# Two-layer adapter kernel: index tables in two loads, a changed warm-up and order of the side work, one kept transfer, M1's identity by VectorE

**Trace summary.** The page is one execution under the profiler, slowest core; times in us unless marked ns, Lnnn a source line. Parts: engine busy times, 40 slices in busy tenths (PEclk is TensorE's granted clock), DMA queues, the critical chain, the costliest instruction groups (busy, mean ns, idle before and its releaser), DMA issues.

```text
span 159.2 us, 3984 instructions
## 1 busy us (share of the span) xinstructions
PE 152.6 (96%) x1566; PEld 134.8 (85%) x1566; DVE 113.7 (71%) x315; ACT 68.3 (43%) x154; POOL 48.2 (30%) x50
## 2 busy tenths in 40 slices
PE   6999899999999799999999999999999999999992
PEld 6987687787787587888998999989999989999991
DVE  0698383789999983895756786768776687765663
ACT  0589754999798444333422203221142202211120
POOL 1350432111469492333333323314332033300000
PEclk9999999999999999999999999999999999999999
DMA  4973999982201600000250111711011110111105
GB/s 140 325 234 116 274 278 391 399 347 78 70 0 25 247 0 4 0 0 0 45 222 0 68 66 33 296 70 66 13 53 70 66 54 16 66 70 66 66 0 198
DMA packets 8369, 18.03 MB, mean 113 GB/s; under 512 B 1176, under 2 KB 1952, under 8 KB 7840
## 3 DMA queue, kind: packets, MB, share of 16 engines
q1 hardware_dynamic: 7616, 16.98, 31.0%
q10 hardware_dynamic: 736, 0.81, 1.5%
HBM read 13.58 MB, written 4.21 MB: 112 GB/s over the span
## 4 chain that ended last, share of the span: by engine, by line
PE 85%; DMA 3%; DVE 3%; POOL 2%; ACT 2%; SPq 1%; issue 1%; POOLq 0%; DVEq 0%; ACTq 0%
PE bank L997 36%; PE bank L967 8%; PE bank L882 7%; PE bank L825 6%; PE bank L840 6%; PE bank L916 5%; PE bank L853 4%; PE bank L921 4%; DMA mid<-kept_rows 2%; PE bank L892 2%; PE bank L787 2%; ACT hact L373 1%; PE bank L903 1%; PE bank L808 1%; DMA kept_rows<-kept 1%; POOL gm L283 1%
## 5 line engine op out<-in xcount | busy, mean ns | idle before, releaser
L456 ACT ACTIVATE g<-top 128x1 f32<-128x1 f32 x16 | 4.7, 295 | 55.7 <-DVE top L713 55.7
L373 ACT ACTIVATE hact<-bank,h_bias 128x512 f32<-128x512 f32 x32 | 20.3, 692 | 2.5 <-PE bank L825 2.3
L997 PE MATMUL bank<-mxh,x1h 128*128 128x392 f32 (+1 forms) x64 | 20.6, 322 | 0.0
L997 PE MATMUL bank<-mxh,wb_h 128*128 128x392 f32 (+1 forms) x64 | 20.6, 322 | 0.0
L840 PEld LDWEIGHTS bank<-small,hact 128*64 128x64 f32 x512 | 16.2, 138 | 4.6 <-issue 4.0
L997 PE MATMUL bank<-mxl,x1h 128*128 128x392 f32 (+1 forms) x64 | 19.9, 311 | 0.0
L997 PE MATMUL bank<-mxl,wb_h 128*128 128x392 f32 (+1 forms) x64 | 19.9, 311 | 0.0
L997 PE MATMUL bank<-mxh,wb_l 128*128 128x392 f32 (+1 forms) x64 | 19.9, 311 | 0.0
L997 PE MATMUL bank<-mxh,x1l 128*128 128x392 f32 (+1 forms) x64 | 19.9, 311 | 0.0
L290 POOL TENSOR_TENSOR wb_l<-w_nat,wb_h 128x512 fp32r<-128x512 f32 x8 | 10.2, 1281 | 29.2 <-ACT wb_h L390 29.2
L840 PE MATMUL bank<-small,hact 128*64 128x64 f32 x512 | 18.4, 225 | 0.0
(11 more groups left out here) (133 smaller groups left out, 339.0 us busy)
## 6 DMA issues: line engine op xcount, KB each, us to landing
xn<-in_x SPq DMA_DIRECT2D x15, 256.0 KB, 4.3
out<-wbase SPq DMA_DIRECT2D x15, 256.0 KB, 2.0
xt<-in_x_t SPq DMA_DIRECT2D x2, 1024.0 KB, 6.5
w_nat<-in_x_t SPq DMA_DIRECT2D x2, 1024.0 KB, 5.0
wbase<-in_W_base SPq DMA_DIRECT2D x4, 256.0 KB, 5.6
w_nat<-in_W SPq DMA_DIRECT2D x4, 256.0 KB, 6.2
mid<-kept_rows SPq DMA_DIRECT2D x4, 136.0 KB, 3.4
xt<-in_dft SPq DMA_DIRECT2D x1, 512.0 KB, 5.1
```

The costliest lines, as they stand in the source:

```text
L373: a.activation(hact[:, t % 3, j, :], bank_a[t % 2][j][:, :], ACT.Gelu, bias=h_bias[:, 2 * t + j:2 * t + j + 1]).then_inc(h_ready, 1)
L997: last = mm(slots[t % 3][h][:, 0:(NX0, NX1)[h]], lhs[grp % 2][:, k, n * P:(n + 1) * P], rhs[:, k, half_x[h]], start=(k == 0 and part == 0) ...
```

**Old kernel.**

| what | value |
|---|---|
| median time, 3 runs | 161.87 us |
| the profiled execution's own time | 161.49 us |
| its span in the profile | 159.2 us |
| TensorE busy | 152.6 us, 96% |
| VectorE busy | 113.7 us, 71% |
| ScalarE busy | 68.3 us, 43% |
| GpSimd busy | 48.2 us, 30% |
| chain that ended last, by engine | PE 85%, DMA 3%, DVE 3%, POOL 2%, ACT 2% |
| granted TensorE clock | 1.00 |

**Task.**

```python
# layer 0: a conditioner by session id, then routed LoRA experts (top 2 of 4)
xm = x * cmask                                  # channels under _lenS
h  = gelu(einsum('bct,bch->bht', xm, W_sess[ids]) + b_sess[ids])
y  = (einsum('bht,hs->bst', h, W2) + b2) * tmask
gates = softmax over the top 2 of (y @ Wr.T)
x1 = x + 4 * sum_e gates_e * ((y @ A_e.T) @ B_e.T)
# layer 1: a base product and routed LoRA (top 2 of 8, plus 5 for the language's expert), then a decoder
z  = x1 @ W.T + 2 * sum_e gate_e * ((x1 @ A_e.T) @ B_e.T)
u  = z @ W_base.T + b_base + 0.5 * sum_e irfft(decoded_e(z))
out = x1 + u
```

**Change tried.**

- The index tables come in two loads: what the selects need first, the rest (time limits, token ids, lane and side tables) second, with a semaphore of their own. W_sess is now the first load on ScalarE's queue, the first x tile the second.
- Warm-up is 13 identity products instead of 16, and 2 instead of 4 stand before the first layer product.
- Gathers 3 and 4 follow tiles 5 and 6 (before: 6 and 8). The decoder's DFT product follows tile 3 (before: 4), its four base products tiles 8 to 11 (before: 9 to 12), with the side work of the other engines moved with them.
- The kept rows are read back in one transfer instead of four.
- M1's identity is no longer added by a product of TensorE at the head of each block; VectorE adds it to the finished sum in its bank, ahead of ScalarE's high part, and the float32r copy of the identity is gone.
- The second half of the last store is issued on ScalarE's queue.

The diff, without the declarations of semaphores and the host's packing of the index table in its new order:

```diff
@@ -34,7 +34,7 @@
     NX0, NX1 = L1C + OA, D - OA
     half_x = (slice(0, NX0), slice(NX0, NX))
     LANG_BIAS, SCALE0, SCALE1, NEG = 5.0, 4.0, 2.0, -3.0e38
-    WARM_UP, KEEP_WARM = 16, 4
+    WARM_UP, KEEP_WARM = 13, 2
     SETS = ((0, 2), (2, 4), (4, 8), (8, 12), (12, 16))
     FOLD = D // 2
     EARLY = 2 * GT
@@ -54,17 +54,17 @@
         bank = [ctx.enter_context(nc.psum_tensor(f"bank{k}", [P, 512], fp32)) for k in range(8)]
 
         ident = sb("ident", [P, P])
-        ident_r = sb("ident_r", [P, P], f32r)
         table = sb("table", [P, 2])
 
-        N_ID = 3 * NB + NT
-        widths = (C, 1, 1, 2, NC, E0, E1, 2, 2, 2, 2)
-        id_b = sb("id_b", [P, N_ID + sum(widths)], i32)
-        sess_b, lens_b, seq_b = (id_b[:, k * NB:(k + 1) * NB] for k in range(3))
-        sess_tok = id_b[:, 3 * NB:N_ID]
-        starts = [N_ID + sum(widths[:k]) for k in range(len(widths))]
-        delta, p_col, in_quad, quad_no, t_col, rev0, lane1, pair, pair_low, enc_side, g_side = (
-            id_b[:, a:a + n].bitcast(fp32) for a, n in zip(starts, widths))
+        FIRST_ID = 2 * NB + C + 4
+        widths = (C, 1, 1, 2, NB, NT, NC, E0, E1, 2, 2, 2, 2)
+        N_ID = 2 * NB + sum(widths)
+        id_b = sb("id_b", [P, N_ID], i32)
+        sess_b, lens_b = (id_b[:, k * NB:(k + 1) * NB] for k in range(2))
+        parts = [id_b[:, 2 * NB + sum(widths[:k]):2 * NB + sum(widths[:k + 1])] for k in range(len(widths))]
+        delta, p_col, in_quad, quad_no = (a.bitcast(fp32) for a in parts[0:4])
+        seq_b, sess_tok = parts[4:6]
+        t_col, rev0, lane1, pair, pair_low, enc_side, g_side = (a.bitcast(fp32) for a in parts[6:])
         t_mask = sb("t_mask", [P, NC, NB])
         in_len = sb("in_len", [P, NB])
         id_sel = sb("id_sel", [P, 2, NB])
@@ -170,9 +171,9 @@
         slots = [(bank[0], bank[1]), (bank[2], bank[3]), (bank[4], bank[5])]
         bank_gh, bank_x, bank_hbias, bank_kept = bank[6], bank[7], bank[6], bank[6]
 
-        GATHER_AT = {0: 1, 2: 2, 6: 3, 8: 4}
-        G_AT = 4
-        WB_AT = {9: 0, 10: 1, 11: 2, 12: 3}
+        GATHER_AT = {0: 1, 2: 2, 5: 3, 6: 4}
+        G_AT = 3
+        WB_AT = {8: 0, 9: 1, 10: 2, 11: 3}
 
         block = ctx.enter_context(nc.Block())
 
@@ -203,13 +204,12 @@
                 sp.wait_ge(half_saved, t + 1)
                 if t == NT - 1:
                     sp.dma_start(out_tiles[:, t, 0:OA], o_sb[:, t % 3, 0:OA]).then_inc(stored[t % 3], 16)
-                    sp.wait_ge(out_saved, NT)
-                    sp.dma_start(out_tiles[:, t, OA:D], o_sb[:, t % 3, OA:D]).then_inc(stored[t % 3], 16)
                     return
                 sp.wait_ge(out_saved, t + 1)
                 sp.dma_start(out_tiles[:, t, :], o_sb[:, t % 3, :]).then_inc(stored[t % 3], 16)
 
-            sp.dma_start(id_b[:, :], ids).then_inc(ids_in, 16)
+            sp.dma_start(id_b[:, 0:FIRST_ID], ids[:, 0:FIRST_ID]).then_inc(ids_in, 16)
+            sp.dma_start(id_b[:, FIRST_ID:N_ID], ids[:, FIRST_ID:N_ID]).then_inc(more_in, 16)
             load_x(1)
             load_x(2)
             sp.wait_ge(x_in[1], 16)
@@ -221,8 +221,8 @@
             sp.dma_start(kept_rows.rearrange("b t n -> t b n"), kept[:, :]).then_inc(kept_out, 16)
             load_x(5)
             sp.wait_ge(kept_out, 16)
-            for b in range(QB):
-                sp.dma_start(mid[b * C:(b + 1) * C, :, :], kept_rows[b, :, :].partition_broadcast(C)).then_inc(kept_in, 16)
+            sp.dma_start(mid[:, :, :].rearrange("p t n -> p (t n)"),
+                         kept_rows.rearrange("b t n -> b (t n)").unsqueeze(1).to_broadcast([QB, C, NT * NM])).then_inc(kept_in, 16)
             sp.dma_start(ax[:, :, :], ax_in_).then_inc(ax_in, 16)
             load_x(6)
             sp.dma_start(b0_t[:, :], b0_in_).then_inc(b0_in, 16)
@@ -246,7 +246,8 @@
                     load_group(NG - 1)
                 store(t)
             for k in range(3):
-                sp.wait_ge(stored[k], 16 * (len(range(k, NT, 3)) + (k == (NT - 1) % 3)))
+                sp.wait_ge(stored[k], 16 * len(range(k, NT, 3)))
+            sp.wait_ge(stored_last, 16)
 
         @block.gpsimd
         def _(pool):
@@ -296,15 +297,12 @@
                     select_half(k, j)
             for k in (3, 4):
                 for j in range(2):
-                    pool.wait_ge(y_done, 2 * (k - 2) + j)
+                    pool.wait_ge(y_done, 2 * (k - 3) + j + 2)
                     select_half(k, j)
             low_part(b1_l[:, :, :], b1_t[:, :, :], b1_h[:, :, :], (b1h_ready, 1), b1l_ready)
-            for k in range(2):
+            for k in range(NC):
                 low_part(w_l[:, k, :], w_nat[:, k, :], w_h[:, k, :], (wh_ready, k + 1), wl_ready)
-            for k in range(2):
-                low_part(w_l[:, k + 2, :], w_nat[:, k + 2, :], w_h[:, k + 2, :], (wh_ready, k + 3), wl_ready)
-                low_part(wb_l[:, k, :], wbase[:, k, :], wb_h[:, k, :], (wbh_ready, k + 1), wbl_ready)
-            for k in range(2, NC):
+            for k in range(NC):
                 low_part(wb_l[:, k, :], wbase[:, k, :], wb_h[:, k, :], (wbh_ready, k + 1), wbl_ready)
             gate_l0(0)
             low_part(mxl[:, :, 0:L1C], ax[:, :, :], mxh[:, :, 0:L1C], (axh_ready, 1), axl_ready)
@@ -319,8 +317,8 @@
         @block.scalar
         def _(act):
             a = nc.scalar
+            act.dma_start(w_sess[:, :, :], w_sess_in).then_inc(sess_in, 16)
             act.dma_start(xn[:, 0, :], x_tiles[:, 0, :]).then_inc(x_in[0], 16)
-            act.dma_start(w_sess[:, :, :], w_sess_in).then_inc(sess_in, 16)
             act.dma_start(b_sess2[:, :], b_sess).then_inc(bsess_in, 16)
             act.dma_start(small[:, :], small_in).then_inc(small_ready, 16)
             act.dma_start(coef[:, :, :, :], coef_in_).then_inc(coef_in, 16)
@@ -338,6 +336,7 @@
             def spread_first():
 
                 act.wait_ge(gather_done, 1)
+                act.wait_ge(more_in, 16)
                 first, end = SETS[0]
                 for b in range(2):
                     a.activation(wg[0:HP, first:end, :, b, :].rearrange("p n a h -> p (n a) h"),
@@ -391,7 +390,7 @@
 
             def m1_high(d):
 
-                act.wait_ge(m1_done, d + 1)
+                act.wait_ge(m1_plus, d + 1)
                 a.activation(mxh[:, d, L1C:NX], bank_m1[d % 2][:, :], ACT.Copy).then_inc(mxh_ready, 1)
 
             def tanh0(batch):
@@ -434,10 +433,10 @@
                 if t == 7:
                     act.wait_ge(b1_in, 16)
                     a.activation(b1_h[:, :, :], b1_t[:, :, :], ACT.Copy).then_inc(b1h_ready, 1)
-                if 9 <= t < 9 + NC:
-                    split_w(t - 9)
-                if 11 <= t < 11 + NC:
-                    split_wb(t - 11)
+                if 7 <= t < 7 + NC:
+                    split_w(t - 7)
+                if 10 <= t < 10 + NC:
+                    split_wb(t - 10)
                 if t == 13:
                     tanh0(0)
             gmt_high(0)
@@ -465,6 +464,9 @@
                     a.activation(ght_h[u % 3], bank_gh[:, 0:P], ACT.Copy).then_inc(ghth_ready, 1)
                 if t % GT == GT - 1 and t // GT + 2 < NG:
                     gmt_high(t // GT + 2)
+            last = NT - 1
+            act.wait_ge(out_saved, NT)
+            act.dma_start(out_tiles[:, last, OA:D], o_sb[:, last % 3, OA:D]).then_inc(stored_last, 16)
 
         @block.vector
         def _(dve):
@@ -501,6 +503,7 @@
             def spread_first():
 
                 dve.wait_ge(gather_done, 1)
+                dve.wait_ge(more_in, 16)
                 first, end = SETS[0]
                 wide = [HP, 2 * (end - first), 2, H]
                 v.tensor_tensor(wg[HP:P, first:end, :, :, :].rearrange("p n a b h -> p (n a) b h"),
@@ -527,7 +530,7 @@
 
                 dve.wait_ge(mid_done, t + 1)
                 if t == 0:
-                    dve.wait_ge(kept_in, 16 * QB)
+                    dve.wait_ge(kept_in, 16)
                 v.scalar_tensor_tensor(mid[:, t, :], mid[:, t, :], b2_col, bank_mid[:, 0:NM], ALU.mult, ALU.add).then_inc(mid_saved, 1)
 
             done0 = [0]
@@ -582,6 +585,14 @@
                 then0(v.tensor_tensor(r0[6][:, :, :], r0[4][:, :, :], s0[7][:, :].unsqueeze(2).to_broadcast(wide), ALU.mult))
                 v.tensor_tensor(gates0[:, batch * EARLY:(batch + 1) * EARLY, :], r0[5][:, :, :], r0[6][:, :, :],
                                 ALU.add).then_inc(gates0_ready, 1)
+
+            def plus_one(d):
+
+                dve.wait_ge(m1_done, d + 1)
+                if d == 0:
+                    dve.wait_ge(ident_ready, 1)
+                at = slice(d * P, (d + 1) * P)
+                v.tensor_tensor(bank_m1[d % 2][:, at], bank_m1[d % 2][:, at], ident[:, :], ALU.add).then_inc(m1_plus, 1)
 
             def m1_low(d):
 
@@ -628,8 +639,6 @@
                     for e in range(1, NE - 1):
                         dve.wait_ge(wsum_step, e)
```

(38 more changed lines are left out.)

**Outcome.** New time over old: 1.032, so slower.

The changed kernel took 167.76 us against 162.31 us before (medians of four runs each). The ratio is 1.032, with a 95% interval of 1.022 to 1.041: it became slower by about 3%, where 2% faster was forecast. The profiled execution took 166.46 us and its span is 164.0 us, 4.8 us more than before.

A forecast was written before the change was run, and what follows sets the result against it. TensorE, busy 96% of the span, was taken to bound the kernel. Terms of 1.3 + 0.7 + 0.8 + 0.2 + 0.2 = 3.2 us, less 0.3 for ScalarE, gave 158.9 us, 157.9 to 160.4 in 8 of 10 cases.

The forecast's parts named there:

- the single kept load: Kept rows, before the first mid sum: one load issued sooner and the decoder product ahead of the wait remove TensorE's idle, 0.7 us.
- the strongest way to slower: ScalarE's fixed order: x tiles and spreads come late for every gather, eating the gain and 0.8 us more; over 1% slower 0.04.
- Start: Kernel start: fewer warm-up and identity products let the first layer product begin near 8.1 instead of 9.40 us, 1.3 us.
- End of layer 0: TensorE's 1.16 us wait for a mid sum at 54.06 us: one base addition moved, GpSimd's low parts earlier, 0.8 us.
- M1: M1 blocks: each identity product dropped from TensorE saves about 0.06 us, four give 0.2 us; VectorE's addition hides.
- Last store: Kernel end: the last store, issued at 156.88 us though its data stood at 156.66 us, goes out sooner, 0.2 us.

**Why the prediction was wrong.**

The forecast was 158.9 us, from a sum of 3.2 us in five terms; the kernel took 167.76 us, 3.2% more than before. The direction was wrong, for two steps, and the first of them is the main cause.

- **Main cause: the single kept load.** The forecast took it as the four loads with less issue time, worth 0.7 us. It took 11.49 us from issue to landing instead of 3.65 us for the last of the four. TensorE stood still for 4.82 us and then worked 4.2 us at half clock, which cost about 1.9 us more. With this load alone put into the kernel before, the time rose from 162.76 to 171.29 us (5.1%); with the four loads put back into the changed kernel, the loss shrank from 3.2% to 0.8%. What made it slow is the shape of its source, 4 rows repeated 32 times: its packets were in flight 3.7 at a time, against 8.4 for four loads of one row repeated 32 times each. With a source of 16 rows repeated 8 times, and the same packets, they were 13.5 at a time and done in 2.6 instead of 8.9 us; that kernel still took 167.26 us, since three more stores delayed the load and TensorE then waited 3.9 us for the spread of the second cause. The packets in flight agree with the Trainium skill's page "DMA: Bandwidth & Descriptors", section "Why a DMA increments its semaphore by 16 and not by 1", by which a transfer uses the largest number of engines, up to 16, that divides the slowest dimension of both its patterns: 4 for this load, 16 for each of the four and for the one of 16 rows. The trace counts packets, not engines. The forecast counted the issue time of the transfer and not its outer count. The other half of the same term, the decoder product ahead of the wait for these rows, was right: with the four loads back TensorE did not wait for them at all, and with four loads and the decoder product behind that wait again it waited 1.5 us.
- **Second cause: gather 4 after tile 6.** It needs ScalarE's spread of gather 3, and ScalarE, in its fixed order, was 3.03 us waiting for x tile 7 (once the four loads were back), whose split starts near 26 us whether TensorE is early or not (26.04 us before, 26.05 us with the four loads back). TensorE waited 3.02 us and then lost about 3.0 us at half clock. The forecast named this path as the strongest way to slower, at 162.7 us, but took only 0.3 us off for it and gave slower by over 1% a chance of 0.04. With the four loads back and this gather one tile later, the time fell to 160.61 us, a ratio of 0.979 (0.970 to 0.988) to the kernel before on that chip; by the shortest runs it is 1.1% under, by the spans of the profiled executions 0.7 us, where the forecast had summed up 3.2 us. The two causes overlap: while the load was late it hid this wait, so they don't add up.
- **The clock.** No term of the sum, nor the way to slower, had a price for what follows an idle stretch. In all three kernels that stood still for 3.0 to 4.8 us in one piece the granted clock halved for 6.8 us.
- **Start, 1.3 us forecast: right at its place, partly lost behind it.** The first layer product began 1.57 us sooner (7.83 for 9.40 us). The last select was done at 4.74 us, well before the gather at 6.22 us, so the warm-up of 13 products set that time and not the selects. The second one began only 0.8 us sooner (10.73 for 11.51 us), since the kept product ahead of it needs VectorE's time masks, which ended at 10.03 us, and TensorE idled 0.75 us there. With four loads but the order of gathers and products of before, the lead was down to 0.1 us at the sixth layer product (24.76 for 24.89 us).
- **End of layer 0, 0.8 us forecast: only 0.3 us there, and lost ahead of it.** With both faults out (four loads, the gather one tile later), TensorE's idle time from 52 to 59 us fell from 1.26 to 0.98 us. But from 28 to 52 us, where it had been busy throughout, it now stood still for 1.1 us, 0.7 us of it for a base addition of VectorE. Its lead over the kernel before was 1.8 us at the sixth layer product (23.07 for 24.89 us) and 0.6 us at M1's first main product (59.02 for 59.63 us).
- **M1, 0.2 us forecast: right mechanism, too small.** One block took 3.26 instead of 3.37 us, so 0.11 us for each identity product and 0.4 us for four, and VectorE's addition made TensorE wait nowhere.
- **Last store, 0.2 us forecast: right.** ScalarE's queue issues it 0.03 us after its data (161.43 for 161.40 us), against 0.22 us before (156.88 for 156.66 us).

The rows for M1 before (its second and third block begin):

```profile
63.84 0.45 PE L882 MATMUL bank<-wb_h,select 128*128 128x512 f32 x1
...
67.21 0.45 PE L882 MATMUL bank<-wb_h,select 128*128 128x512 f32 x1
```

and the same two places of the kernel with four loads and the later gather:

```profile
63.22 0.39 PE L893 MATMUL bank<-wb_h,select 128*128 128x512 f32 x1
...
66.48 0.39 PE L893 MATMUL bank<-wb_h,select 128*128 128x512 f32 x1
```

**What to carry to other kernels.**

Before several DMAs are merged into one, look at the outermost count of the source as well as at that of the destination: a broadcast written as 4 rows times 32 repeats ran with 3.7 packets in flight, and one of 16 rows times 8 repeats with 13.5. When side work is moved forward on the engine that sets the time, follow the feeding engine's fixed order back to the transfer it waits for: work that doesn't need the transfer is late with it. And price an idle stretch of TensorE with the half clock behind it; after 3.0 us of idle it cost another 3.0 us in the execution that was traced.

**What the runs showed that was not expected.**

- What an idle stretch costs in clock did not grow with its length, by one traced execution each. After 3.0 us without work (four loads back) the half clock lasted 6.8 us, nearly all of them work; after 4.8 us (the changed kernel) 6.8 us, with 4.2 us of work in them; after the 8.9 us of the single load in the kernel before 10.2 us, with 4.8 us of work in them (read from the trace's record of the clock). Where ScalarE's spread was moved up and TensorE waited only 2.0 us, the clock was halved for 3.4 us all the same, from 1.4 us after the work had begun again.
- The transfers around the slow one were late too: in the changed kernel the x tiles issued from 8 to 30 us took 10.1 us to land (median of six; before 6.4 us, of eight), and ScalarE waited 7.15 us for one. With the four loads back its longest such wait was 3.03 us.
- A wait can be masked by a longer one. The wait for the spread is in no row of the changed kernel, and appeared at its full 3.0 us once the load was mended.
